# Router logits made from raw rows inside the second attention, rows normalized by ScalarE beside the choice of experts

**Trace summary.** How to read it: one execution, slowest core, us unless ns; L and a number is a source line. 1 busy time by engine, 2 the same in 40 slices (tenths; PEclk the granted TensorE clock), 3 DMA queues, 4 the chain that set the end, 5 groups by cost and what they waited for, 6 DMA issues and landing times. The chain is left out here.

```text
span 1673.1 us, 38353 instructions
## 1 busy us (share of the span) xinstructions
PE 1400.7 (84%) x12961; PEld 1175.0 (70%) x12990; DVE 1196.8 (72%) x2886; ACT 898.8 (54%) x1879; POOL 1088.8 (65%) x826
## 2 busy tenths in 40 slices
PE   2789999999868866888888887574999999999996
PEld 2567767777646644666656665474999999999996
DVE  3568888787948853999999999558555555565553
ACT  1667777777733325565665663220455565555553
POOL 4777878787525522777777677204777777777774
PEclk9899999999979987999999998658999999999998
DMA  6666766767510016545445443391777777777774
GB/s 212 153 163 168 172 200 148 208 159 188 158 57 0 0 44 120 116 106 119 115 106 124 109 101 69 110 405 36 205 220 216 208 218 205 215 217 201 220 210 111
DMA packets 115612, 255.60 MB, mean 153 GB/s; under 512 B 14880, under 2 KB 74528, under 8 KB 109280
## 3 DMA queue, kind: packets, MB, share of 16 engines
q1 hardware_dynamic: 74832, 151.32, 34.9%
q0 software_dynamic: 37440, 102.26, 22.3%
q10 hardware_dynamic: 3280, 1.25, 0.3%
HBM read 193.70 MB, written 61.08 MB: 152 GB/s over the span
## 5 line engine op out<-in xcount | busy, mean ns | idle before, releaser
L1153 POOL TENSOR_TENSOR c_pr<-c_ex,c_rden 128x1024 f32<-128x1024 f32 x128 | 253.2, 1980 | 129.2 <-DVE c_rden L1206 105.9
L2001 PE MATMUL e_ps_y<-e_w_high,e_hT 128*128 128x256 f32 x1248 | 231.8, 285 | 12.0 <-DMA e_w_low<-weights_low,low_at 11.6
L1985 PE MATMUL e_ps_h<-e_rowsT,e_w_high 128*128 128x256 f32 x1248 | 238.3, 284 | 1.9 <-DMA e_w_low<-weights_low,low_at 1.9
L1818 ACT ACTIVATE e_h<-e_ps_h,e_b_now 128x256 f32<-128x256 f32 x312 | 129.6, 466 | 168.9 <-PE e_ps_h L1985 150.4
L333 ACT ACTIVATE a_pr<-a_masked,a_nmx 128x256 f32<-128x256 f32 x512 | 216.9, 498 | 2.8 <-DVE a_nmx L484 2.8
L1876 POOL DMA_INDIRECT e_w_low<-weights_low,low_at x156 | 164.5, 1055 | 59.2 <-issue 35.7
L2001 PEld LDWEIGHTS e_ps_y<-e_w_high,e_hT 128*128 128x128 f32 x1248 | 191.0, 189 | 16.6 <-issue 16.1
L1985 PEld LDWEIGHTS e_ps_h<-e_rowsT,e_w_high 128*128 128x128 f32 x1248 | 200.6, 192 | 2.5 <-issue 2.5
L484 DVE CUSTOM_DVE_ANT_0 a_masked<-a_ps_s,a_mask_f 128x256 f32<-128x256 f32 x512 | 186.2, 420 | 7.8 <-PE a_ps_s L648 4.1
L1922 DVE TENSOR_TENSOR e_hT<-e_h,e_hT 128x512 fp32r<-128x512 f32 x156 | 108.4, 695 | 110.4 <-ACT e_hT L1826 108.3
L1187 DVE TENSOR_REDUCE c_mxb<-c_ps_s 128x64 bf16<-128x1024 f32 x128 | 153.2, 1197 | 47.6 <-PE c_ps_s L1307 43.8
(11 more groups left out here) (224 smaller groups left out, 3145.0 us busy)
## 6 DMA issues: line engine op xcount, KB each, us to landing
a_w_whole<-in_w SPq DMA_DIRECT2D x16, 1024.0 KB, 7.5
weights_low<-a_w_low SPq DMA_DIRECT2D x16, 1024.0 KB, 5.6
w<-in_w SPq DMA_DIRECT2D x8, 2048.0 KB, 22.5
a_k_stacked<-k_parts SPq DMA_DIRECT2D x96, 128.0 KB, 10.9
c_k_stacked<-k_parts SPq DMA_DIRECT2D x96, 128.0 KB, 4.5
k_parts<-a_k_parts SPq DMA_DIRECT2D x16, 384.0 KB, 2.6
q_parts<-a_q_parts SPq DMA_DIRECT2D x16, 384.0 KB, 2.4
a_q_stacked<-q_parts SPq DMA_DIRECT2D x16, 384.0 KB, 9.3
```

Source lines behind the costliest of these rows:

```text
L1153: pool.tensor_tensor(pr[:, i, :, qs].rearrange("p h q -> p q h"), ex[:, i % 2, qs, :], rden[:, (2 * i + u) % DENS, :].unsqueeze(2).to_broa ...
L1818: last = act.activation(h[:, p % 2, i, :], ps_h[:, f, :], ACT.Relu, bias=b1[:, f:f + 1])
L1985: last = pe.matmul(ps_h[:, f, :], w1_pair((w_high, w_low)[a], p)[:, c, P * (f % 2):P * (f % 2 + 1)], rowsT[b][:, c, :], start=c == 0 and ( ...
L2001: last = pe.matmul(ps_y[:, t, :], hT[a][:, p % 2, i, P * t:P * (t + 1)], w2_pair((w_high, w_low)[b], p)[:, i, :], start=p == 0 and t == 0 ...
```

**Old kernel.**

| what | us |
|---|---|
| median of 3 runs | 1669.93 (1665.07 to 1673.42) |
| the profiled execution | 1674.84 |
| its span in the profile | 1673.1 |
| last statistics of the second attention end | 1067.1 |
| first instructions of `route` | 1070.4 |
| first row tile normalized in `route` | 1077.17 |
| the chain of waits of `experts` begins | 1167.51 |

**Reference program.**

```python
def _layernorm(x, axis=-1, eps=1e-05):
    m = jnp.mean(x, axis=axis, keepdims=True)
    v = jnp.var(x, axis=axis, keepdims=True)
    return (x - m) / jnp.sqrt(v + eps)
...
    # _L1_xattn_ref
    scores = jnp.einsum('bhqd,bhkd->bhqk', q, k) / jnp.sqrt(jnp.float32(D_K))
    probs = jax.nn.softmax(scores, axis=1)
    attn = jnp.einsum('bhqk,bhkd->bhqd', probs, v)
    return combined @ Wo.T + bo
...
    # _L1_ffn_ref
    logits = jnp.einsum('bsd,de->bse', x, router_w) + router_b
    topk_scores, topk_idx = jax.lax.top_k(logits, TOP_K)
    topk_gates = jax.nn.softmax(topk_scores, axis=-1)
...
    x = x + _L0_xattn_ref(_layernorm(x), ctx_1024, ctx_1024, mask, ...)
    x = x + _L0_ffn_ref(_layernorm(x), ...)
    x = x + _L1_xattn_ref(_layernorm(x), ctx_1024, ctx_1024, ...)
    x = x + _L1_ffn_ref(_layernorm(x), ...)
```

**Change tried.** The router's weights are loaded in the second attention, and their column means are subtracted there, so that a product with raw rows equals one with mean-free rows. For each row tile, once it has its final value, ScalarE copies it, TensorE turns it (two transposes), ScalarE copies the result out of PSUM, TensorE multiplies by the centred weights (two products of 8 columns), and ScalarE keeps the 8 logits. These steps stand in fixed places of the unit order; the output product of the first tile of a batch and its residual add move one unit later, and one more batch at either end is taken out of the loop. In `route` the loop over pairs is gone: the logits are scaled by the reciprocal deviation and the bias is added, in two instructions, after two constant loads; ScalarE normalizes the 32 tiles in place; the weight loads no longer wait for the constants.

```diff
--- before.py
+++ after.py
@@ -954,6 +954,8 @@
         bq, bk = sb("bq", [P, KC]), sb("bk", [P, KC])
         bv, bo = sb("bv", [P, D]), sb("bo", [P, D])
         minus_i = sb("minus_i", [P, P], BF16)
+        wr, mean_of, wr_centred = sb("wr", [P, KC, E]), sb("mean_of", [P, P]), sb("wr_centred", [P, KC, E])
+        row, xT = sb("row", [P, D]), sb("xT", [P, KC, P])
...
         def batches(eng, body):
             body(0, 0, True, False, True)
-            with eng.Fori(1, B - 4, 2) as b:
-                body(b, 1, False, False, True)
-                body(b + 1, 0, False, False, True)
-            body(B - 3, 1, False, False, True)
+            body(1, 1, False, False, True)
+            with eng.Fori(2, B - 5, 2) as b:
+                body(b, 0, False, False, True)
+                body(b + 1, 1, False, False, True)
+            for b in (B - 4, B - 3):
+                body(b, b % 2, False, False, True)
             body(B - 2, 0, False, False, False)
             body(B - 1, 1, False, True, False)
 
...
+            act.dma_start(wr[:, :, :], d["wr"].rearrange("(c p) e -> p c e", p=P)).then_inc(wr_in, 16)
             act.wait_ge(setup, 1)
             act.activation(rstd[:, 1, :], rstd[:, 0, :], ACT.Sqrt).then_inc(sd_ready, 1)
             act.wait_ge(misc_in, 16 * 4)
...
                 last.then_inc(v_ready, 1)
+
+            def copy_row(j):
+
+                act.wait_ge(x_ready, 3 * j + 4)
+                if not isinstance(j, int) or j > 0:
+                    act.wait_ge(t_ps, j)
+                act.activation(row[:, :], kit.x[:, bass.ds(j, 1), :].rearrange("p t c -> p (t c)"), ACT.Copy).then_inc(row_ready, 1)
+
+            def take_xT(j):
+
+                act.wait_ge(t_ps, j + 1)
+                act.activation(xT[:, :, :], ps_a[:, 1, :].rearrange("p (c t) -> p c t", c=KC), ACT.Copy).then_inc(xT_ready, 1)
+
+            def take_logits(j):
+
+                act.wait_ge(l_ps, j + 1)
+                act.activation(kit.lg[:, bass.ds(j, 1), :], ps_a[:, 1:2, 0:E], ACT.Copy).then_inc(lg_ready, 1)
 
             def take_o(j):
                 act.wait_ge(pv_done, 2 * j + 2)
@@ -1096,25 +1120,36 @@
 
             def body(b, par, first, last, ahead):
                 numerators(b, 0, 0)
+                if not isinstance(b, int) or b >= 2:
+                    take_logits(2 * b - 3)
                 numerators(b, 0, 1)
                 if ahead:
                     step_xnT(b + 2)
                 numerators(b, 1, 0)
                 if ahead:
                     q.take_part(act, b + 2, par, 0, q_ps, ps_b, bq)
...
+                if not first:
+                    copy_row(2 * b - 2)
                 numerators(b, 1, 1)
+                if not first:
+                    take_xT(2 * b - 2)
                 if ahead:
                     k.take_part(act, b + 2, par, 0, k_ps, ps_k, bk)
                 numerators(b, 2, 0)
                 if not first:
                     take_o(2 * b - 1)
+                    take_logits(2 * b - 2)
                 numerators(b, 2, 1)
                 if ahead:
                     take_parts(b + 2, par, 1)
                 numerators(b, 3, 0)
                 if ahead:
                     take_parts(b + 2, par, 2)
+                if not first:
+                    copy_row(2 * b - 1)
                 numerators(b, 3, 1)
+                if not first:
+                    take_xT(2 * b - 1)
                 take_o(2 * b)
                 if not last:
                     step_v(b + 1, 1 - par)
@@ -1122,7 +1157,12 @@
                     normalize(b + 3)
 
             batches(act, body)
+            take_logits(2 * B - 3)
             take_o(2 * B - 1)
+            for j in (2 * B - 2, 2 * B - 1):
+                copy_row(j)
+                take_xT(j)
+                take_logits(j)
 
         @block.gpsimd
...
+            dve.memset(mean_of[:, :], 1.0 / D).then_inc(wr_ready, 1)
             dve.wait_ge(misc_in, 16 * 4)
+            dve.wait_ge(wr_mean, 1)
+            dve.tensor_tensor(wr_centred[:, :, :], wr[:, :, :], ps_a[:, 0:1, 0:E].to_broadcast([P, KC, E]), ALU.subtract)\
+                .then_inc(wr_ready, 1)
             dve.wait_ge(sd_ready, 1)
             dve.reciprocal(rstd[:, 0, :], rstd[:, 1, :]).then_inc(setup, 1)
             dve.tensor_scalar(shift_mean[:, 0, :], kit.mv[:, :, 0], -1.0, None, ALU.mult).then_inc(setup, 1)
...
                         maxima(b, i, u, rows)
                         if i > 0:
                             denominators(b, i - 1, u, first and i < 3, rows)
                         elif not first:
                             denominators(b - 1, U - 1, u, False)
-                        if not first and (i, u) in ((0, 1), (3, 0)):
+                        if not first and (i, u) in ((1, 0), (3, 0)):
                             add_rows(b - 1, 1 - par, i // 3)
 
             batches(dve, body)
...
             def step_y(j):
                 pe.wait_ge(oT_ready, j + 1)
+                if not isinstance(j, int) or j > 0:
+                    pe.wait_ge(lg_ready, j)
+                else:
+                    pe.wait_ge(wr_ready, 2)
                 for g in range(KC):
                     last = pe.matmul(ps_a[:, 0, :], oT[:, g, :], wo[:, g, :], start=g == 0, stop=g == KC - 1)
                 last.then_inc(y_ps, 1)
...
                                      skip_group_check=True)
                 last.then_inc(pv_done, 1)
 
+            def turn_row(j):
+
+                pe.wait_ge(row_ready, j + 1)
+                for c in range(KC):
+                    last = pe.transpose(ps_a[:, 1, P * c:P * (c + 1)], row[:, P * c:P * (c + 1)], kit.ident[:, :])
+                last.then_inc(t_ps, 1)
+
+            def logits(j):
+
+                pe.wait_ge(xT_ready, j + 1)
+                for c in range(KC):
+                    last = pe.matmul(ps_a[:, 1, 0:E], xT[:, c, :], wr_centred[:, c, :], start=c == 0, stop=c == KC - 1)
+                last.then_inc(l_ps, 1)
+
+            pe.wait_ge(wr_in, 16)
+            pe.wait_ge(wr_ready, 1)
+            for c in range(KC):
+                last = pe.matmul(ps_a[:, 0, 0:E], mean_of[:, :], wr[:, c, :], start=c == 0, stop=c == KC - 1)
+            last.then_inc(wr_mean, 1)
             step_k(0, 0)
             step_xnT(0)
             step_q(0)
...
+                if not isinstance(b, int) or b >= 2:
+                    logits(2 * b - 3)
                 if ahead:
                     if first:
                         pe.wait_ge(q.parted, 2)
                     else:
                         pe.wait_ge(v_ready, b + 1)
                     step_xnT(b + 2)
-                if not first:
-                    pe.wait_ge(x_ready, 6 * b - 5)
-                    step_y(2 * b - 2)
                 shift(b, 0, 1)
                 scores(b, 1, 0, par)
                 if not first:
                     values(b - 1, 2, 1 - par)
+                    pe.wait_ge(x_ready, 6 * b - 5)
+                    step_y(2 * b - 2)
                 shift(b, 1, 0)
                 scores(b, 1, 1, par)
                 if ahead:
...
                     values(b - 1, 3, 1 - par)
                 if ahead:
                     pe.wait_ge(k.parted, b + 2)
                     step_k(b + 2, par)
                 shift(b, 2, 0)
                 scores(b, 2, 1, par)
+                if not first:
+                    logits(2 * b - 2)
                 if ahead:
                     q.subtract(pe, b + 2, par, 0, ps_b, minus_i)
                     k.subtract(pe, b + 2, par, 0, ps_k, minus_i)
@@ -1397,6 +1468,8 @@
                 shift(b, 3, 1)
                 if not last:
                     scores(b + 1, 0, 0, 1 - par)
+                if not first:
+                    turn_row(2 * b - 1)
                 values(b, 1, par)
                 if not last:
                     if ahead:
...
             batches(pe, body)
+            logits(2 * B - 3)
             values(B - 1, 2, 1)
             pe.wait_ge(x_ready, 6 * B - 5)
             step_y(2 * B - 2)
             values(B - 1, 3, 1)
+            turn_row(2 * B - 2)
+            logits(2 * B - 2)
             pe.wait_ge(x_ready, 6 * B - 2)
             step_y(2 * B - 1)
+            turn_row(2 * B - 1)
+            logits(2 * B - 1)
 
 
...
         in_column = sb("in_column", [P, 2, CHUNK, COLS])
-        empty, token_f = sb("empty", [P, COLS]), sb("token_f", [P, COLS])
+        spent = low[:, :, :].rearrange("p t e -> p (t e)")
+        empty, token_f = spent[:, 0:COLS], spent[:, P:P + COLS]
         past = at_column[:, 0, 0, 0:E // RT, :].rearrange("p k c -> p (k c)").rearrange("p (t e) -> p t e", e=E)
         past_n = sb("past_n", [P, SLOT_TILES])
         part_no, low_at = sb("part_no", [P, W_PARTS]), sb("low_at", [P, SLOT_TILES, W_PARTS])
-        ps_x = ctx.enter_context(nc.psum_tensor("r_ps_x", [P, 2, KC, PAIR * P], F32))
-        ps_l = ctx.enter_context(nc.psum_tensor("r_ps_l", [P, 2, 512 // E, E], F32))
```

(146 more changed lines are left out.)

**After the run.** Run time went down by 1.4%.

The changed kernel takes 1645.13 us (median of 4 runs, 1641.72 to 1651.09) against 1670.11 for the kernel before in the same comparison: ratio 0.9863, 95% interval 0.9843 to 0.9883, so 25 us faster.

| stretch | before, us | after, us | difference |
|---|---|---|---|
| start to the first instruction of the second attention (code untouched) | 611.3 | 614.4 | +3.1 |
| second attention, to the first instruction of the router phase | 459.1 | 461.9 | +2.7 |
| router phase, to the first gather of the experts | 97.8 | 68.9 | -28.9 |
| experts | 504.8 | 503.9 | -0.9 |

The account below looks back on a forecast made before the run. VectorE was taken to bound the second attention, with engines taking turns in the router phase. From 1669.9 us, 32 off for the router phase, plus 3 inside batches and 4 behind the last, gave 1645 us, between 1630 and 1661.

Parts of the forecast that it names:

- The gain in the router phase: Router phase: the loop's 41.0 us on VectorE go, but DMAs and later constants hold the gain to 32 us.
- The size of the constants' delay: Start of the router phase: the last constant, now loaded beside the weights, comes about 8 us later.
- The second limit of the phase: End of the router phase: its DMAs, started some 6 us earlier, end near 1128 us, the sorting near 1134.
- The reading of the loop: Router phase's logits loop: VectorE, TensorE and ScalarE take turns over 16 pairs, nothing overlaps; 41.0 us on VectorE.
- VectorE stays the bound and most of it hides: Second attention: added TensorE and ScalarE work mostly hides behind VectorE; 3 us allowed in all, 4 us behind the last batch.
- TensorE's added work: Second attention: four transposes and four thin products per batch of about 25 us, around 1.4 us.
- The way to slower: Router phase: constants wait behind all weights to about 1128 us; kernel about 1687 us; chance of slower 0.05.

**Why the prediction was right, and where only its sum was.**

The forecast was 1645 us, between 1630 and 1661, and 1645.13 us were measured. The main cause is the one it named: the loop that made the logits, 41.0 us ahead of the choice of experts, left the router phase, which fell from 97.8 to 68.9 us. With that loop put back in place of the steps in the attention, from raw rows and with ScalarE still normalizing them, the phase took 97.9 us again and the kernel 1663.4.

**The gain in the router phase, forecast 32 us, measured 28.9.** The mechanism was right: the nine small constants now travel beside the 16 MB of expert weights, and VectorE waits for the last of them ahead of the choice. The size of the constants' delay was off. I estimated that the last one comes 8 us later; VectorE got past it 6.0 us into the phase before and 17.8 us into it after, 11.8 us later. It stood 9.7 us at that wait. With the wait moved behind the choice the phase took 63.0 us and the kernel 1638.7 (against 1645.1). The Trainium skill, "DMA: Bandwidth & Descriptors", section "Queues, rings and completion order", says that each DMA engine takes turns between the queues it has work for, a packet at a time; by that rule a small load beside a large one of another queue is slowed but not held to its end. The trace agrees: a 2 KB constant landed 13.3 us after its issue with the weights in flight, against 1.7 us on empty queues, and long before the last of the weights.

**The second limit of the phase.** I said that weights and stores end about 58 us into the phase, ahead of the sorting. That was right: in the changed kernel the sorting is the last to arrive, and the DMA engines fall idle at about 58 us. The limit is real, but small: with all constants fetched in the second attention the choice started 15 us earlier, and the phase ended only 9.5 us earlier, at 59.4 us. Of the 5.5 us that are missing, the weights and stores account for 2.9; about 2.5 are a wait of VectorE for an exponential that stands behind 16 normalizations on ScalarE, which the forecast did not have and which cost only 0.3 us in the changed kernel.

**The reading of the loop was wrong.** I wrote that in the loop that made the logits VectorE, TensorE and ScalarE take turns over the pairs of row tiles and nothing overlaps. TensorE was the bound: busy 6.00 of 6.00 us, at a granted clock of 0.50, 1.2 GHz. In the kernel with the loop put back VectorE had 2.8 us of work in it instead of 21.4, and a pair still took 2.45 us. The sum was not touched, since I took the loop's whole length; a forecast for the normalization alone would have failed.

**"VectorE stays the bound and most of it hides", the step that failed.** I allowed 3 us for the work inside the batches of the second attention and 4 for the last tiles; the attention phase grew by 2.7 us in all, which looks like hiding. It is two larger effects of opposite sign. Without the per-tile steps (row copy, turn, product with the router's weights, copies) the phase took 446.1 us instead of 461.9, so that the steps cost 15.8 us: 0.90 us in each batch of 25.65, some 13 us together, and about 2.4 us behind the last maximum. The kernel before with nothing but the output product of a batch's first tile moved one unit later, and its residual add and statistics with it, had a period of 24.77 us instead of 25.39, so that this move gave 9.4 us between the first maximum and the last; the forecast gave it no term. How much of it comes from TensorE and how much from the later add and statistics was not measured apart. Together this move and the steps would lengthen the stretch between these maxima by 3.5 us; it grew by 2.4, and the difference is not explained. The forecast also had TensorE's added work at 1.4 us a batch, where its busy time grew by 2.0, and took the rest of TensorE's 84% as room. But the busy share is a mean over a batch. A batch is eight units, each with scores and a shift on TensorE and a maximum on VectorE between them; in the kernel before, five of the eight have a pause of TensorE of 0.4 to 0.8 us ahead of their shift and three have none. Out of one of the three the change took the output product; into the other two it put the turns of the batch's two row tiles, 0.44 us each. With only the row copies and the turns kept of the steps, the period was 25.65 us, as with all of them.

**The way to slower** that I named, the constants waiting behind all of the weights, did not come about: they landed 4 to 13 us after their issue, not 50.

**The hit to a tenth of a microsecond is luck.** By phase, the forecast was -32 and +7, and the traces have -28.9 and +2.7; the errors offset each other, and single runs of the changed kernel differ by 9 us.

**What to carry to other kernels.**

In a pipeline of units, price new work on an in-order engine by the stretch that it lands in: where the next hand-over follows without a pause, every microsecond shows, and in a unit with a pause it is free up to the length of the pause. Here 2 us of added TensorE work a batch cost 0.9 us, nearly all of it by the place of the two turns, and moving one existing product, with the residual add behind it, gave 0.6 us a batch back. And ask of every small load that loses its head start over a large one when it is needed: a wait for constants set ahead of work that doesn't use them cost 6 us here.

**What the runs showed of the hardware that I had not expected.**

In the kernel before TensorE ran the loop of the router phase without a pause for some 36 us (6.00 of 6.00 us in every stretch from 1084 to 1114, and 3.00 of 3.00 us before and behind them), and its granted clock stayed at 0.50 (1.2 GHz) all that time. In the sorting behind it the clock rose within the first group of products (1138 to 1144 us, 5.89 of 6.00 us busy), and it stayed at 1.00 (2.4 GHz) where TensorE then waited for VectorE between groups. Three stretches of the kernel before:

```profile
1096.00:1102.00 6.00, 6.00 (x31) 6.00 (x31) 3.03 (x11) 1.19 (x2) 0.00 (x0) 0.50 1.02 409
...
1138.00:1144.00 6.00, 5.89 (x32) 5.63 (x32) 5.70 (x6) 0.00 (x0) 3.44 (x2) 0.76 0.00 0
...
1150.00:1156.00 6.00, 3.88 (x28) 3.40 (x26) 6.00 (x5) 0.00 (x0) 4.07 (x2) 1.00 0.01 3
```

The Trainium skill, "TensorE: Matmul & The Clock Gate", section "Part 1: The HAM clock gate (the "warmup" mystery)", has 1.2 GHz as the idle and 2.4 GHz as the busy state, and says that sustained matmul activity releases the throttle. The two levels agree with the rows; the loop does not agree with the rest, and the measurement decides: 6.00 of 6.00 us busy, clock 0.50. Why, no run here shows.
